# One kernel, five edits: half b's query clamps on GpSimd, residual sums folded into the last layer's centring products, the up matrix loaded last, a shorter opening for half a, and new order tables

## The chip, the cores and the metric

The kernel runs on all 8 cores of one Trainium2 chip. Every core computes the same program on its own part of the tokens; nothing is exchanged between cores. The time is the device time of the slowest core in microseconds (us). Engines are named as in the profile: PE is TensorE, DVE is VectorE, ACT is ScalarE, POOL is GpSimd, SP is the queue that issues the DMA transfers.

## The reference

The input is two sequences of 1024 tokens with 128 channels. After a first layer norm it goes through eight layers of a linear attention without softmax, and, beside them, through a mixture of 32 experts (top 4, in 4 of 8 groups) with a shared expert. Per layer:

```python
Q  = elu(x @ Wq + bq) + 1                    # 16 heads of 64: 1024 columns
Kf = elu(x @ Wk + bk) + 1
V  = x @ Wv + bv
KV, sumK = sum_s(Kf * V), sum_s(Kf)          # elementwise, over the tokens
att = Q * KV / (Q * sumK + 1e-6)
y = gelu(att @ Wo + bo)
x = layer_norm(y + residual)                 # first norm
h = gelu(gelu(x @ W1 + b1) @ W2 + b2)
x = layer_norm(h + residual)                 # second norm, the next layer's state
```

The result is x + s * silu(mixture), with x the input and s the layers' output.

## The kernel before

**Tiling.** A core holds one whole sequence, transposed: 128 channels on the partitions, 1024 tokens along the row, in two halves, a and b, of 512. Its own 256 tokens come first, and the last layer makes queries, norms and the small network for these alone. The 1024 attention columns are 8 blocks of 128, so a step is called for instance `q:3_b`: the query product of block 3 for half b. Every product for q, k and v is split into three (upper and lower parts of the state and of the weights: `state_h`, `state_l`, `w_h`, `w_l`), and lands in one of 8 banks of 128x512.

**A block on its way.** For keys: product (`k`), exponential on ScalarE (`exp_k`), the curve elu+1 with a sum over tokens on VectorE (`phi_k`), the product with v and its sum (`kv`, behind the product `v`). For queries: product (`q`), `exp_q` on ScalarE, then a clamp to integer steps on VectorE (`curve_q`, line 690: minimum with 1, times 2^24, written as int32 in place), `phi_q` on VectorE, then a logarithm (`lnphi`) and a tanh (`tanh`) on ScalarE, which stand for the quotient. Queries live in a ring of 20 buffers. `sums`, `half`, `lnc` and `mean` make the per-column constants; `scale_wo:0` and `scale_wo:1` (line 736) scale the output matrix with them, four blocks each. Then come the output products (`out`), `wsum` on GpSimd, the product `const` and `bias_y` for the constant part, and `gelu_y`.

**Norms.** `sum1` adds the residual on VectorE, `centre1` is a product with the centring matrix, `square1` a square on ScalarE, `var1` a product that averages, `ln_var1` and `rstd1` are on ScalarE, `norm1` on VectorE. `mid_hi` and `mid_lo` split the result, `up` and `down` are the small network with `hidden` and `gelu_down` on ScalarE, and `sum2` to `norm2` is the second norm. `state_hi` and `state_lo` (lines 847 and 851) split the new state, on which the next layer's products wait. Half b's norms use split products (`y_hi`, `y_lo`, `sq_hi`, `sq_lo`).

**Function tables.** ScalarE's functions lie in two tables, one for exponential and logarithm, one for tanh and gelu; `use` loads the other one where a step needs it.

**Between the layers.** The next layer's weights are scaled and split by VectorE (`upper_q`, `split_q`, `upper_u` and so on) and GpSimd (`split_v`, `split_u`). `pair_up` to `pair_product` compute the experts two at a time, three pairs per layer, in whatever room is left.

**What sets the order.** Tables of step names: `PE_ORDER`, `ACT_ORDER`, `DVE_ORDER`, `POOL_ORDER` for a cycle (one per layer), `PE_LAST` and the like for the last layer, and `BANK_STEPS`, which says which steps share a bank. A step with a dash belongs to the layer before. Each engine runs its list in order, and semaphores make it wait. A step that takes a bank waits for the reader of the step that had the bank before it.

**The opening.** `statistics`, `normalise` and the transposes of the tokens come ahead of layer 0, together with the first weights' splitting; TensorE runs products of no use (`keep_busy`, `WARM`) while it waits.

## Time and profile before

| | |
|---|---|
| median of 3 runs | 604.03 us (592.78, 604.03, 604.10) |
| the profiled execution | 592.79 us, span 591.1 us |
| cores | spans 588.5 to 591.1 us, granted clock 0.990 to 0.996 |
| TensorE busy | 549.5 us, 93% |
| VectorE busy | 499.7 us, 85% |
| ScalarE busy | 518.8 us, 88% |
| GpSimd busy | 80.2 us, 14% |
| DMA | 27.79 MB, mean 47 GB/s |

The busy times lie beside each other, since the engines work side by side, and the recorded durations of neighbours on one engine overlap too. So a row's duration is longer than the distance to the next row's start where nothing waits. Times on a row are from the start of the span.

### The profile page before, as it was taken

Reading aid. Unit: us, or ns where it says so; the run is one execution under the profiler, and the core shown is the slowest. Engines: PE = TensorE matmul, PEld = TensorE weight load, DVE = VectorE, ACT = ScalarE, POOL = GpSimd, SP = SyncE. Lnnn points to the kernel's source line nnn. Section 1 sums busy time; section 2 is a strip of 40 time slices with the busy share of each in tenths; the row PEclk is TensorE's granted clock in tenths of the full one; section 3 lists DMA queues with packets and bytes.
Section 4 is the critical chain, followed back from the end, with each engine's and each line's share of the span. In section 5 each row is a group of like instructions: output and inputs, shape, how many; then the busy total and the mean of one; then the engine's idle time right before and its main releaser. Section 6 shows DMA issues by size and latency. Waiting matters only on the chain.

```text
span 591.1 us, 7431 instructions; the slowest of 8 cores (588.5 to 591.1 us)
## 1 busy us (share of the span) xinstructions
PE 549.5 (93%) x1950; PEld 354.9 (60%) x1950; DVE 499.7 (85%) x1296; ACT 518.8 (88%) x795; POOL 80.2 (14%) x149
## 2 busy tenths in 40 slices
PE   5899998999989999899998999989999899999985
PEld 5575445764557645576455764657746577465873
DVE  6899589995799958999589995899958999589962
ACT  2799888899988999889998899988999889998584
POOL 2500013001230011200113001130010300104000
PEclk7999999999999999999999999999999999999998
DMA  7260005000032000500005000050000510030000
GB/s 221 58 225 22 16 0 143 2 18 19 0 65 108 18 18 2 140 30 19 18 1 167 4 19 18 1 139 32 17 20 1 125 45 0 2 120 18 2 0 11
DMA packets 15610, 27.79 MB, mean 47 GB/s; under 512 B 2320, under 2 KB 4816, under 8 KB 15312
## 3 DMA queue, kind: packets, MB, share of 16 engines
q1 hardware_dynamic: 15424, 27.21, 15.9%
q8 instruction: 16, 0.26, 0.2%
q14 instruction: 26, 0.21, 0.1%
q10 hardware_dynamic: 144, 0.10, 0.1%
HBM read 27.14 MB, written 0.16 MB: 46 GB/s over the span
## 4 chain that ended last, share of the span: by engine, by line
DVE 46%; PE 29%; issue 15%; ACT 9%; DMA 1%; DVEq 0%; ACTq 0%
PE bank L1147 14%; DVE phi_k L675 11%; DVE query L696 8%; DVE phi_k L684 7%; DVE query L690 4%; ACT L897 2%; PE bank L1218 2%; DVE state L828 2%; PE bank L1176 1%; PE bank L1206 1%; ACT query L982 1%; PE bank L1200 1%; PE bank L1196 1%; PE bank L1188 1%; PE bank L1197 1%
## 5 line engine op out<-in xcount | busy, mean ns | idle before, releaser
L1147 PE MATMUL bank<-query,wo_scaled 128*128 128x512 f32 (+1 forms) x240 | 107.3, 583 | 2.5 <-issue 2.0
L957 ACT ACTIVATE phi_k<-bank,bias_k_steps 128x512 int32<-128x512 f32 x128 | 87.4, 692 | 24.6 <-PE bank L1110 24.3
L897 ACT ACT_TABLE_LOAD x76 | 97.5, 1283 | 1.4
L675 DVE SCALAR_TENSOR_TENSOR phi_k<-bank,bias_k,phi_k 128x512 f32<-128x512 f32 x128 | 93.7, 745 | 2.7 <-ACT phi_k L957 2.7
L964 ACT ACTIVATE query<-bank,table_f 128x512 f32<-128x512 f32 (+1 forms) x120 | 79.3, 674 | 11.2 <-PE bank L1110 10.4
L696 DVE SCALAR_TENSOR_TENSOR query<-bank,bias_q,query 128x512 f32<-128x512 f32 (+1 forms) x120 | 85.5, 727 | 0.2
L684 DVE CUSTOM_DVE_ANT_0 phi_k<-phi_k,bank 128x512 f32<-128x512 f32 x128 | 85.0, 682 | 0.0
L1147 PEld LDWEIGHTS bank<-query,wo_scaled 128*128 128x128 f32 x240 | 44.2, 190 | 50.9 <-issue 38.7
L982 ACT ACTIVATE query<-query,half_ln_c 128x512 f32<-128x512 f32 (+1 forms) x120 | 74.3, 696 | 0.4 <-DVE half_ln_c L711 0.3
L969 ACT ACTIVATE query<-query 128x512 f32<-128x512 f32 (+1 forms) x120 | 69.9, 614 | 0.1
L1104 PE MATMUL bank<-state_h,wk_h 128*128 128x512 f32 x128 | 53.1, 415 | 11.1 <-DVE state_h L847 6.9
L1033 POOL TENSOR_TENSOR wv_l<-raw_v,wv_h 128x128 fp32r<-128x128 f32 x64 | 37.3, 618 | 160.2 <-DVE wv_h L864 159.7
L1104 PE MATMUL bank<-state_h,wq_h 128*128 128x512 f32 (+1 forms) x120 | 47.3, 394 | 7.0 <-ACT y L1022 5.2
L828 DVE SCALAR_TENSOR_TENSOR mid<-bank,table_g,y 128x512 f32<-128x512 f32 (+1 forms) x15 | 11.0, 733 | 50.2 <-ACT y L1027 50.2
L1206 PE MATMUL bank<-hidden,ff 128*128 128x512 f32 (+1 forms) x120 | 53.4, 578 | 0.0
L1110 PE MATMUL bank<-state_l,wk_h 128*128 128x512 f32 x128 | 51.6, 403 | 0.9
L1104 PE MATMUL bank<-state_h,wv_h 128*128 128x512 f32 x128 | 51.8, 405 | 0.6
L1105 PE MATMUL bank<-state_h,wk_l 128*128 128x512 f32 x128 | 50.8, 397 | 0.0
L1105 PE MATMUL bank<-state_h,wv_l 128*128 128x512 f32 x128 | 50.6, 395 | 0.0
L1110 PE MATMUL bank<-state_l,wv_h 128*128 128x512 f32 x128 | 50.6, 395 | 0.0
L690 DVE TENSOR_SCALAR query<-query 128x512 int32<-128x512 f32 (+1 forms) x120 | 50.1, 419 | 0.0
L1085 POOL TENSOR_TENSOR wo_scaled_sum<-wo_scaled 128x512 f32<-128x512 f32 x7 | 9.0, 1281 | 284.3 <-DVE wo_scaled L736 284.3
(178 smaller groups left out, 1011.1 us busy)
## 6 DMA issues: line engine op xcount, KB each, us to landing
raw_k<-in_wqkv SPq DMA_DIRECT2D x16, 256.0 KB, 6.1
raw_q<-in_wqkv SPq DMA_DIRECT2D x16, 256.0 KB, 6.8
raw_v<-in_wqkv SPq DMA_DIRECT2D x16, 256.0 KB, 6.5
wo<-in_wo SPq DMA_DIRECT2D x16, 256.0 KB, 2.7
w<-in_w SPq DMA_DIRECT2D x1, 2176.0 KB, 12.8
up<-in_ff SPq DMA_DIRECT2D x8, 256.0 KB, 3.1
ff<-in_ff SPq DMA_DIRECT2D x8, 256.0 KB, 6.7
spread<-weight_columns SPq DMA_DIRECT2D x10, 192.0 KB, 4.9
```

The source lines that it names most:

```text
L675: v.scalar_tensor_tensor(out=place, in0=bank_of("k", b, h)[:, :], scalar=bias_k1[:, layer, b:b + 1], in1=place.bitcast(I32), op0=ALU.add, ...
L684: v.tensor_tensor_reduce(place[:, :], place[:, :], bank_of("v", b, h)[:, :], 1.0, 0.0, ALU.mult, ALU.add, part_kv[:, h, b:b + 1]).then_inc ...
L690: v.tensor_scalar(place.bitcast(I32), place, 1.0, Q_STEPS, ALU.min, ALU.mult)\
L696: v.scalar_tensor_tensor(out=place, in0=bank_of("q", b, h)[:, 0:n], scalar=bias_q1[:, layer, b:b + 1], in1=place.bitcast(I32), op0=ALU.add ...
L897: sc.preload_act_table_set(name)
L957: sc.activation(phi_k[u % RING_K][:, :].bitcast(I32), bank_of("k", b, h)[:, :], ACT.Exp, scale=1.0 / K_STEPS, bias=bias_k_steps[:, layer, ...
L964: sc.activation(query[u % RING_Q][:, 0:n], bank_of("q", b, h)[:, 0:n], ACT.Exp, scale=1.0 / Q_STEPS, bias=table_f[:, layer, 0, b:b + 1]).t ...
L982: sc.activation(query[u % RING_Q][:, 0:n], query[u % RING_Q][:, 0:n], ACT.Tanh, scale=0.5, bias=half_c[:, b:b + 1]).then_inc(tanh_done, 1)
L1104: pe.matmul(o, w_h[m][g][:, cols], state_h[:, at], start=True, stop=False)
L1105: pe.matmul(o, w_l[m][g][:, cols], state_h[:, at], start=False, stop=False)
L1110: pe.matmul(o, w_h[m][g][:, cols], state_l[:, at], start=False, stop=True).then_inc(ready, 1)
L1147: pe.matmul(bank_of(kind, 0, h)[:, 0:n], wg[:, b, :], query[u % RING_Q][:, 0:n], start=(b == 0), stop=(b == CB - 1)).then_inc(out_done[h], 1)
```

## The change

Five edits, the last of them new tables for the order.

1. The clamp `curve_q` of half b goes from VectorE to GpSimd in the seven full layers; in the last layer all eight of its clamps (256 wide) go there. The ring of queries grows from 20 to 22.
2. In the last layer the residual isn't added by `sum1` and `sum2`. New products `pre1` and `pre2` put the centred residual (from `state_h` and `state_l`, and from `y_h` and `y_l`) into the bank, and `centre1`, `centre2` add the centred new part to it.
3. On SP, the load of the next up matrix is issued last in a layer, and `split_u` and `upper_u` move in the tables.
4. Ahead of layer 0 only half a is opened; half b's statistics, norm, transposes and copies run between the first steps. TensorE's warm-up grows. The loads come in the order k, v, q of the first group, then of the second.
5. The tables and `BANK_STEPS` are new. `pair_up:2` for instance stands between `v:5_b` and `v:6_b`, ahead of the output products, where it stood behind `out:2_a`.

```diff
-            RING_K, RING_Q = 7, 20
+            RING_K, RING_Q = 7, 22
...
-            WARM = (10, 4)
+            WARM = (36, 14)
+            TURN_STEP = 8
...
+            def sum_in_bank(layer, h):
+
+                return layer == LAST and h == 0
...
             PE_ORDER = """
...
+                k:1_b v:5_a k:2_b k:3_b q:4_b v:6_a k:4_b v:7_a k:5_b v:0_b k:6_b q:5_b k:7_b q:6_b q:7_b v:1_b v:2_b v:3_b
+                v:4_b v:5_b pair_up:2- v:6_b v:7_b pair_spread:1 out:0_a out:1_a out:2_a out:3_a out:4_a out:5_a out:6_a
...
             POOL_ORDER = """
-                split_v:1- split_u- wsum split_v:0
+                curve_q:0_b curve_q:1_b curve_q:2_b curve_q:3_b curve_q:4_b curve_q:5_b curve_q:6_b curve_q:7_b wsum
+                split_v:0 split_u- split_v:1
...
-                for m in (1, 0, 2):
-                    for g in range(2):
+                sp.dma_start(table_f[:, :, :, :], t["table_f"]).then_inc(table_f_in, 16)
+                for g in range(2):
+                    for m in (1, 2, 0):
                         load_projection(sp, 0, m, g)
...
-                    if layer < LAST:
-                        sp.wait_ge(up_split, layer + 1)
-                        load_up(sp, layer + 1)
...
                     load_ff2(layer)
+                    if layer < LAST:
+                        sp.wait_ge(up_split, layer + 1)
+                        load_up(sp, layer + 1)
...
                 statistics(0)
+                normalise(0)
                 bias_tables()
+                split_query_weights(0)
+                state_lower_part(0)
                 statistics(1)
-                normalise(0)
-                normalise(1)
-                state_lower_part(0)
-                split_query_weights(0)
-                late_opening = {3: (split_query_weights, 1), 6: (state_lower_part, 1)}
+                late_opening = {4: (normalise, 1), 8: (split_query_weights, 1), 12: (state_lower_part, 1)}
...
                 for kind, layer, h, b in steps(POOL_ORDER, POOL_LAST):
+                    if kind == "curve_q":
+                        u = unit(layer, h, b)
+                        pool.wait_ge(exp_q_done, u + 1)
+                        place = query[u % RING_Q][:, 0:N]
+                        pool.tensor_scalar(place.bitcast(I32), place, 1.0, Q_STEPS, ALU.min, ALU.mult)\
+                            .then_inc(curve_done[h], 1)
...
+                turn(0)
+                keep_busy(WARM[1])
+                for at_step, fill in enumerate(steps(PE_ORDER, PE_LAST)):
+                    if at_step == TURN_STEP:
+                        turn(1)
...
+                    elif kind in ("pre1", "pre2"):
+
+                        at = tokens(layer, h)
+                        o = bank_of(kind, None, h)[:, 0:width(layer)]
+                        wait_bank(pe, fill)
+                        if kind == "pre1":
+                            upper, lower = state_h, state_l
+                            at_least(pe, state_upper[h], layer)
+                        else:
+                            upper, lower = y_h, y_l
+                            pe.wait_ge(mid_upper[h], layer + 1)
+                        pe.matmul(o, centre_r[:, :], upper[:, at], start=True, stop=False)
...
+                        ins = pe.matmul(o, centre_r[:, :], lower[:, at], start=False, stop=False)
```

What the tables do to the order is seen at three places. The first is VectorE in a middle layer, from the last step of `mean:0` to past `scale_wo:0`. L684/L695 (before/after) is `kv`, L690 the clamp, L696/L710 `phi_q`, L736/L750 `scale_wo`. Before:

```order
L724 SCALAR_TENSOR_TENSOR half_mean_v<-ratio,half_bv 128x4
L696 SCALAR_TENSOR_TENSOR query19<-bank5,bias_q1,query19 128x512
L736 TENSOR_TENSOR wo_scaled<-wo0,half_mean_v 128x512
L690 TENSOR_SCALAR query0<-query0 128x512
L684 ISA phi_k5,part_kv<-phi_k5,bank6 128x512
L684 ISA part_kv 128x1
L696 SCALAR_TENSOR_TENSOR query0<-bank2,bias_q1,query0 128x512
L684 ISA phi_k6,part_kv<-phi_k6,bank1 128x512
L684 ISA part_kv 128x1
L690 TENSOR_SCALAR query1<-query1 128x512
```

After:

```order
L738 SCALAR_TENSOR_TENSOR half_mean_v<-ratio,half_bv 128x4
L710 SCALAR_TENSOR_TENSOR query17<-bank7,bias_q1,query17 128x512
L695 ISA phi_k4,part_kv<-phi_k4,bank4 128x512
L695 ISA part_kv 128x1
L750 TENSOR_TENSOR wo_scaled<-wo0,half_mean_v 128x512
L695 ISA phi_k5,part_kv<-phi_k5,bank0 128x512
L695 ISA part_kv 128x1
L695 ISA phi_k6,part_kv<-phi_k6,bank5 128x512
L695 ISA part_kv 128x1
L695 ISA phi_k0,part_kv<-phi_k0,bank1 128x512
```

The clamps behind the first scaling are gone. One `kv` stands between `mean:0` and the scaling now (it stood ahead of `mean:0`), and the `phi_q` beside it is that of block 5 of half b, where it was that of block 3.

The second place is ScalarE in the same layer, from `lnc` to the first norm (L982/L1002 is `tanh`, L969/L989 `lnphi`, L1000/L1020 `gelu_y`, L1014/L1034 `square1`). Before:

```order
L976 ACTIVATE ln_c<-guard 128x4
L897 ACT_TABLE_LOAD
L982 ACTIVATE query<-query,half_ln_c 128x512 x11
L897 ACT_TABLE_LOAD
L969 ACTIVATE query<-query 128x512 x5
L897 ACT_TABLE_LOAD
L982 ACTIVATE query<-query,half_ln_c 128x512
L1000 ACTIVATE y<-bank,bias_y 128x512
L982 ACTIVATE query<-query,half_ln_c 128x512 x4
L1014 ACTIVATE y<-bank 128x512
L897 ACT_TABLE_LOAD
```

After:

```order
L996 ACTIVATE ln_c<-guard 128x4 x2
L920 ACT_TABLE_LOAD
L1002 ACTIVATE query<-query,half_ln_c 128x512 x9
L920 ACT_TABLE_LOAD
L989 ACTIVATE query<-query 128x512 x3
L920 ACT_TABLE_LOAD
L1002 ACTIVATE query<-query,half_ln_c 128x512 x2
L1020 ACTIVATE y<-bank,bias_y 128x512
L1002 ACTIVATE query<-query,half_ln_c 128x512 x4
L1034 ACTIVATE y<-bank 128x512
L1002 ACTIVATE query<-query,half_ln_c 128x512
L920 ACT_TABLE_LOAD
```

Three `lnphi` stand between the tanhs where five stood, and `gelu_y` of half a comes behind eleven tanhs instead of twelve.

The third place is GpSimd's queue in a middle layer (L1085/L1115 is `wsum`, L1033/L1053 the splits, L1089 the clamp). Before:

```order
L1085 TENSOR_TENSOR wo_scaled_sum<-wo_scaled 128x512
L1085 TENSOR_TENSOR wo_scaled_sum<-wo_scaled_sum 128x256
L1085 TENSOR_TENSOR wo_scaled_sum<-wo_scaled_sum 128x128
L1033 TENSOR_TENSOR wv_l<-raw_v,wv_h 128x128 x8
L1033 TENSOR_TENSOR up_l<-up,up_h 128x128 x4
```

After:

```order
L1089 TENSOR_SCALAR query<-query 128x512 x8
L1115 TENSOR_TENSOR wo_scaled_sum<-wo_scaled 128x512
L1115 TENSOR_TENSOR wo_scaled_sum<-wo_scaled_sum 128x256
L1115 TENSOR_TENSOR wo_scaled_sum<-wo_scaled_sum 128x128
L1053 TENSOR_TENSOR wv_l<-raw_v,wv_h 128x128 x4
L1053 TENSOR_TENSOR up_l<-up,up_h 128x128 x4
L1053 TENSOR_TENSOR wv_l<-raw_v,wv_h 128x128 x4
```

Eight clamps stand ahead of `wsum`, and the split of the up matrix stands between the two splits of the value weights.

## Rows read from the trace of the kernel before

**Rows 1.** one cycle in the windows view: us, each engine's busy us (instructions)

```profile
282.00:356.00 74.00, 70.84 (x246) 44.87 (x245) 64.49 (x160) 68.28 (x104) 9.45 (x15) 1.00 0.14 42
```

**Rows 2.** timeline, VectorE, S, N, S: start us, us, engine, line, operation

```profile
277.08 0.68 DVE L736 TENSOR_TENSOR wo_scaled<-wo,half_mean_v 128x512 f32<-128x512 f32 x1
...
312.22 0.73 DVE L828 SCALAR_TENSOR_TENSOR state<-bank,table_g,y 128x512 f32<-128x512 f32 x1
...
351.40 0.68 DVE L736 TENSOR_TENSOR wo_scaled<-wo,half_mean_v 128x512 f32<-128x512 f32 x1
```

**Rows 3.** timeline, VectorE in the projections of layer 3, GpSimd idle

```profile
248.65 0.48 DVE L847 TENSOR_SCALAR state_h<-state,table_g 128x512 fp32r<-128x512 f32 x1
...
250.05 0.75 DVE L696 SCALAR_TENSOR_TENSOR query<-bank,bias_q,query 128x512 f32<-128x512 f32 x1
250.71 0.74 DVE L675 SCALAR_TENSOR_TENSOR phi_k<-bank,bias_k,phi_k 128x512 f32<-128x512 f32 x1
...
252.04 0.42 DVE L690 TENSOR_SCALAR query<-query 128x512 int32<-128x512 f32 x1
252.37 0.68 DVE L684 CUSTOM_DVE_ANT_0 phi_k<-phi_k,bank 128x512 f32<-128x512 f32 x1
```

**Rows 4.** timeline, ScalarE from the first tanh to the next layer's exp_k

```profile
274.75 6.85 ACT L982 ACTIVATE query<-query,half_ln_c 128x512 f32<-128x512 f32 x11
...
282.92 2.71 ACT L969 ACTIVATE query<-query 128x512 f32<-128x512 f32 x5
...
305.46 2.10 ACT L1005 ACTIVATE hidden<-bank,table_g 128x512 f32<-128x512 f32 x3 [0.23 <-PE bank L1200]
307.89 0.60 ACT L1014 ACTIVATE y<-bank 128x512 f32<-128x512 f32 x1 [0.33 <-PE bank L1176]
...
310.58 0.69 ACT L1022 ACTIVATE y<-bank,ln_eps 128x512 f32<-128x512 f32 x1
...
315.25 0.69 ACT L957 ACTIVATE phi_k<-bank,bias_k_steps 128x512 int32<-128x512 f32 x1
```

**Rows 5.** GpSimd, groups by line and shape: xcount | busy us, mean ns

```profile
L1085 POOL TENSOR_TENSOR wo_scaled_sum<-wo_scaled 128x512 f32<-128x512 f32 x7 | 9.0, 1281 | 284.3 <-DVE wo_scaled L736 284.3
...
L1061 POOL CAST up_h<-up 128x512 fp32r<-128x512 f32 x1 | 0.6, 613 | 0.0
```

**Rows 6.** timeline, GpSimd's sum and VectorE's phi_q beside it

```profile
282.82 1.28 POOL L1085 TENSOR_TENSOR wo_scaled_sum<-wo_scaled 128x512 f32<-128x512 f32 x1 [42.20 <-DVE wo_scaled L736]
...
282.66 2.06 DVE L696 SCALAR_TENSOR_TENSOR query<-bank,bias_q,query 128x512 f32<-128x512 f32 x3
```

**Rows 7.** one line's instructions, the clamp: duration ns min/median/max

```profile
L690 DVE TENSOR_SCALAR query<-query x120: 282/420/682, 17.8 to 567.3; 128x512 int32<-128x512 f32 x112, 128x256 int32<-128x256 f32 x8
```

**Rows 8.** timeline, VectorE one layer earlier, GpSimd's splits beside it

```profile
238.66 0.79 DVE L847 TENSOR_SCALAR state_h<-state,table_g 128x512 fp32r<-128x512 f32 x1
...
240.23 0.94 DVE L794 SCALAR_TENSOR_TENSOR y<-mid,table_g,y 128x512 f32<-128x512 f32 x1
...
242.27 0.74 DVE L675 SCALAR_TENSOR_TENSOR phi_k<-bank,bias_k,phi_k 128x512 f32<-128x512 f32 x1
```

**Rows 9.** timeline, ScalarE in the last layer's norms

```profile
574.22 1.28 ACT L897 ACT_TABLE_LOAD   x1
575.57 0.39 ACT L1014 ACTIVATE y<-bank 128x256 f32<-128x256 f32 x1
...
583.00 1.28 ACT L897 ACT_TABLE_LOAD   x1
```

**Rows 10.** TensorE's warm-up, its clock (behind busy us), VectorE's first phi_k

```profile
2.58 2.93 PE L1115 MATMUL bank<-average 128*128 128x128 f32 x12 [2.58 <-POOL tie L1050]
...
5.30 1.11 PE L1115 MATMUL bank<-average 128*128 128x128 f32 x8
...
10.40:15.30 4.90, 4.89 (x20) 0.50 0.76 242
...
17.11 0.75 DVE L675 SCALAR_TENSOR_TENSOR phi_k<-bank,bias_k,phi_k 128x512 f32<-128x512 f32 x1 [2.71 <-ACT phi_k L957]
```

180 lines of the change are left out of this document (98 added, 82 removed), and 16 rows, old and new, of the table BANK_STEPS.

## Prediction

> **What bounds the kernel now.** I read the cores' spans first (all eight within 588.5 to 591.1 us), then the busy shares of one whole cycle, then VectorE, ScalarE and TensorE in order of time through it. The profiled execution took 592.79 us with a span of 591.1, so 1.7 us lie outside the span. My sum is made against 592.79. The median of the three runs shown, 604.03, lies 11.24 above it and the lowest, 592.78, on it; the forecast is for executions like the profiled one.
>
> One middle cycle has TensorE busy 70.84 us of 74, ScalarE 68.28, VectorE 64.49 [rows 1]: no engine has much room, so the question is which of them ends each stretch. I cut the cycle at two events. S is the start of the first scaling of the output matrix on VectorE (`scale_wo:0`, after which the output products begin), N the start of half a's second norm (`norm2_a`, after which the next layer's projections begin). S is at 277.08 and 351.40, N at 312.22 [rows 2]: a cycle is 74.32 us, 35.14 from S to N and 39.18 from N to the next S.
>
> From N to S VectorE works without a gap: an operation takes as long as the distance to the next, 0.66 us for a `phi_q`, 0.33 for a clamp (`curve_q`), since the recorded 0.75 and 0.42 overlap [rows 3]. TensorE starts late in this stretch because VectorE empties its banks late. From S to N ScalarE has hardly a gap: from the first tanh at 274.75 to the logarithm at 310.58 it waits twice, 0.23 and 0.33 us [rows 4]. TensorE is nearly full there too.
>
> **The clamps, seven layers.** 56 clamps leave VectorE, 8 per layer, each worth 0.33 us there [rows 3]: 2.64 us a layer, 18.5 us in all. That is the tempting number, and most of it is not on the path. Ahead of S stood 12 of the 16 clamps, and now stand 8: 4 x 0.33 = 1.32 us less. But the new table puts `phi_q:4_b` and `phi_q:5_b` ahead of S too (14 `phi_q` where 12 stood): 2 x 0.66 = 1.32 us more. The sum up to S is unchanged. The other four clamps leave the stretch from the first to the second scaling and from there to the half-a norm, where VectorE has time to spare. What the earlier `phi_q` buy is on ScalarE: 3 logarithms (`lnphi`) instead of 5 stand between the tanhs, and each is 2.71 / 5 = 0.54 us [rows 4]. So S to N shrinks by 2 x 0.54 = 1.08 us, plus at most the two waits, 0.56. I take 1.5 of this 1.1 to 1.65: TensorE's own stretch shrinks by more (below), so it will not hold ScalarE back. The number of table loads in the cycle stays at ten.
>
> A clamp on GpSimd is not in this trace. The nearest rows are GpSimd's one-input cast of the same size, 0.61 us, and its two-input sum of that size, 1.28 us [rows 5]. I take 0.8, nearer to the cast, since a clamp has one input. Neither end matters for the sum, since the wait is covered: from `phi_q:0_b` to `phi_q:4_b` VectorE has 4 `phi_q`, 6 `phi_k` and 3 `kv`, about 8.5 us at the spacings of [rows 3] (0.66 each; `kv` at 0.6, its recorded 0.68 less the same overlap), while GpSimd makes 4 more clamps, and the first has some 2 us of lead. Up to 2.1 us per clamp it hides. The Trainium skill (GPSIMD Engine Reference, Elementwise — side-by-side cycle accounting) measures 769 ns for a 512-element one-input loop, and with it the sum would be the same.
>
> Does GpSimd at work slow VectorE? While GpSimd ran its sum from 282.82 for 1.28 us, three `phi_q` ran from 282.66 for 2.06 us: 2 x 0.66 + 0.74, just as without it [rows 3, 6]. `phi_k` and `kv` have the same kinds of operands, one from a bank and one not. A clamp on VectorE can suffer: the median is 420 ns, the longest 682 [rows 7]. The new table issues all of half a's clamps before `phi_q:0_b`, so at most one per layer meets a clamp of GpSimd, 0.26 us; I book 0.
>
> **Up matrix last.** GpSimd's splits ran over N: with them `state_h` took 0.79 us and the sum of half b's residual 0.94, without them `state_h` 0.48 [rows 3, 8]. In the new queue of GpSimd the splits end before N (behind the clamps and `wsum`), so this handoff loses some 0.8 us of work on VectorE. But the next thing needs ScalarE: `exp_k:0_a` starts at 315.25 and takes 0.69 [rows 4], so its result is there at N + 3.72, whatever VectorE does, and by then two table loads and `gelu_down_b` have passed. In the layer before, `phi_k:0_a` started at 242.27, which is N + 4.37, with that layer's N a cycle before 312.22, at 237.90 [rows 8]. So only about 0.4 us of the 0.8 are gained per layer. On SP the load of the up matrix moves behind seven others and behind `down_ready`; it is needed only at `upper_u` near the end of the next cycle, tens of us later, and the loads of `wo` queued behind it have a cycle as well. Nothing.
>
> **Pair products.** `pair_up:2` moves ahead of the output products, where TensorE waits for VectorE anyway. It takes 0.86 us off TensorE from S to N, and with it TensorE follows ScalarE. No separate gain.
>
> **The last layer.** Two residual sums leave VectorE, about 0.48 us each, and four short products are added inside TensorE's waits. I book nothing: the next step, ScalarE's square, stands behind a table load from 574.22 for 1.28 us and starts at 575.57, so it would start at 575.5 without the sum as well; the second square stands behind the load from 583.00, which ends at 584.28 [rows 9]. There are two more table loads in this layer (79 instead of 77 in all), 2.6 us of ScalarE, while TensorE is bound there by its own work. The clamps (0.2 us each at this width) leave a VectorE that bounds nothing. The experts' products all stand behind `var1_a` now, which costs some 0.3 us after the norm; the better handoff gives 0.3. Sum 0, with 2 either way.
>
> **The opening.** TensorE's warm-up grows from 20 records to 72. In the trace 12 take 2.93 us and the next 8 together 1.11, with the tail of the last in it, so some 0.11 each [rows 10]. From 2.58 on that makes 2.6 + 60 x 0.11, until about 11.9, where the transposes of half a began near 10.4. Then come 28 records more, 3.1 us: `k:0_a` at about 15.5. It runs at the full clock then: in the old trace TensorE was granted 0.50 (1.2 GHz) from 10.4 to 15.3, after an idle time [rows 10]. What counts is VectorE's first `phi_k`, at 17.11 in the old [rows 10]: it moves only to about 17.2, since ScalarE no longer copies half b's state and the second weights between `k:0_a` and `exp_k:0_a`. Behind it stand 1.6 us more of norm steps for half b, and 4 clamps less against 2 `phi_q` more. The 1.6 us are partly paid by clamps that the splits slow less. Together +0.7 us at the first S.
>
> **Sum.** Opening +0.7; S to N in layer 0, where VectorE has routing steps mixed in and I grant only the logarithms, -1.0; S to N in layers 1 to 6, 6 x -1.5 = -9.0; six handoffs x -0.4 = -2.4; last layer 0. That is -11.7: 592.8 - 11.7 = 581.1, told as 581, 2.0% less.
>
> **Rivals.** (1) The new order brings waits of its own: it has less slack, since ScalarE, TensorE and VectorE all lie within some 0.3 us of each other at half a's centring and at the first up products. Two waits of 0.5 us more per cycle return 7 us: 588. For it: the old order has only two waits, of 0.23 and 0.33, where it was nearly full [rows 4]. (2) Further gain: TensorE had 74 - 70.84 = 3.2 us idle per cycle [rows 1]. If the handoff gives its whole 0.8 and S to N the whole 1.65, that is 0.55 x 6 = 3.3 more; with an even opening (0.7) and 2 us from the last layer it is 575. (3) The shared port. If clamps on GpSimd meet half a's clamps on VectorE throughout, 8 x 0.26 = 2.1 us per layer come back [rows 7]: 581 + 7 x 2.1 = 595.8. Against it stands the order, above. The Trainium skill (Perfetto Trace Analysis, Optimizing Scalar/DVE Operations) warns that moving work between GpSimd and VectorE might not help, because the two share a port. The spacing of `phi_q` in [rows 6] does not bear this out for the work that stands beside the clamps. (4) Slower: a clamp that writes integers could be slow on GpSimd. Beyond 2.1 us per clamp, `phi_q:4_b` waits for five of them, 5 us per layer for each us more. At 2.8 us per clamp it is 581 + 7 x 3.5 = 605.5, slower by over 2%; at 3, 612. Against it: no row of GpSimd of this size is over 1.28 us [rows 5]. (5) That it does not do what it says: for the residual sums this is my forecast (0), for the clamps I see no way.
>
> **How the numbers follow.** Forecast, 576 to 586: 0.58. Rival 1, 586 to 594: 0.21. Rival 2, 571 to 576: 0.09. Rival 3: 0.06. Rival 4: 0.04. The rest, 0.02, is a stall that I don't see. The range 573 to 595 leaves out a third of rival 2 and rivals 3 and 4, some 0.15. A measurement of this kernel tells about 2% from no change, 12 us: the line is at 580.9, through the middle of the forecast. Faster by over 2%: a little over half of the forecast's mass and rival 2, 0.42. Within 2%: 0.51. Slower: 0.07.
>
> **What would show it.** Right: about 0.8 us per clamp on GpSimd; a cycle of about 72.4 between scalings; no wait of `phi_q` for GpSimd; `state_h` for half a at 0.48; VectorE's idle time per cycle up by over 2 us, nearly all between S and N; `square1_a` in the last layer still right behind its table load; first `phi_k` near 17.2. Wrong: a `phi_q` that waits for GpSimd, `phi_k` or `kv` over 0.75, a centring product that waits in each cycle, or a cycle under 71.5.

## The result, and the profile after

The changed kernel takes 586.18 us (median of four runs, 585.89 to 586.75). Its ratio to the kernel before is 0.9889 (95% interval 0.9866 to 0.9913): 1.1% less, where 581.0 and 2.0% less were forecast. The profiled execution took 586.75 us with a span of 585.0 (591.1 before). So 6.1 us of span were gained, and 11.7 were forecast. In some runs the cores of one die, or of both, run at a lower clock throughout; ratios leave these runs out, and where a program has no other run, its cores 0 to 3 are read, which kept the clock.

The page of the changed kernel, busy us and share of the span by engine:

```profile
PE 555.1 (95%) x2026; PEld 360.9 (62%) x2026; DVE 477.1 (82%) x1230; ACT 519.3 (89%) x797; POOL 184.7 (32%) x213
```

VectorE lost 22.6 us of work, GpSimd got 104.5. One cycle, in the windows view (the columns of [rows 1]):

```profile
382.00:454.80 72.80, 70.86 (x247) 44.75 (x247) 61.86 (x152) 68.22 (x104) 23.40 (x23) 1.00 0.17 43
```

It answers to [rows 1]: 72.8 instead of 74.3, TensorE's work the same. The two cuts of the prediction, S, N and S, in the timeline of VectorE:

```profile
348.30 0.69 DVE L750 TENSOR_TENSOR wo_scaled<-wo,half_mean_v 128x512 f32<-128x512 f32 x1
...
381.99 0.75 DVE L847 SCALAR_TENSOR_TENSOR state<-bank,table_g,y 128x512 f32<-128x512 f32 x1 [2.58 <-ACT y L1047]
...
421.13 0.69 DVE L750 TENSOR_TENSOR wo_scaled<-wo,half_mean_v 128x512 f32<-128x512 f32 x1
```

Against [rows 2], S to N is 33.69 (35.14 before) and N to S 39.14 (39.18). Read off in the same way for all layers, on the slowest core of each kernel:

| stretch | before | after | measured | forecast |
|---|---|---|---|---|
| start to first S | 52.23 | 55.36 | +3.1 | +0.7 |
| S to N, layer 0 | 36.96 | 35.62 | -1.3 | -1.0 |
| S to N, layers 1 to 6 | 210.5 | 201.9 | -8.6 | -9.0 |
| N to S, six times | 235.5 | 234.8 | -0.8 | -2.4 |
| last N to the end | 55.9 | 57.4 | +1.5 | 0 |
| sum | | | -6.1 | -11.7 |

**S to N.** ScalarE's wait ahead of half a's second square, one cycle earlier, and then ScalarE from the first tanh on, answering to [rows 4]: three logarithms where five stood.

```profile
377.91 0.60 ACT L1034 ACTIVATE y<-bank 128x512 f32<-128x512 f32 x1 [0.37 <-PE bank L1227]
...
418.86 5.62 ACT L1002 ACTIVATE query<-query,half_ln_c 128x512 f32<-128x512 f32 x9
...
425.80 1.67 ACT L989 ACTIVATE query<-query 128x512 f32<-128x512 f32 x3
```

A cycle has 1.45 us less from S to N. Two logarithms less are 1.04 of it (2.71 - 1.67). ScalarE's two waits, which the forecast let shrink from 0.23 and 0.33 us, are 0.34 and 0.37 now. Another 0.26 was gained right ahead of N, where the forecast looked for nothing. Before, ScalarE's root was done at 311.93, but VectorE was still at another step and began N at 312.22 [rows 2]:

```profile
311.43 0.86 DVE L767 SCALAR_TENSOR_TENSOR expert_hidden<-bank,b,expert_hidden 128x256 f32<-128x256 f32 x2
```

Now VectorE waits 2.58 us for the root, as the row of N above shows, and begins at once. The last 0.15 us are open.

**N to S.** VectorE behind N, and the steps `sums` (L717 and L720, `guard`) just ahead of S; then GpSimd's clamps there:

```profile
382.77 0.49 DVE L870 TENSOR_SCALAR state_h<-state,table_g 128x512 fp32r<-128x512 f32 x1
...
385.99 0.75 DVE L686 SCALAR_TENSOR_TENSOR phi_k<-bank,bias_k,phi_k 128x512 f32<-128x512 f32 x1
...
416.31 0.43 DVE L720 TENSOR_SCALAR guard<-sum_k 128x4 f32<-128x4 f32 x1
416.38 0.35 DVE L717 TENSOR_TENSOR sum_k<-part_k 128x4 f32<-128x4 f32 x1
416.79 0.52 DVE L720 TENSOR_SCALAR guard<-sum_k 128x4 f32<-128x4 f32 x1
417.23 0.67 DVE L695 CUSTOM_DVE_ANT_0 phi_k<-phi_k,bank 128x512 f32<-128x512 f32 x1
```

```profile
401.09 7.58 POOL L1089 TENSOR_SCALAR query<-query 128x512 int32<-128x512 f32 x4 [27.72 <-ACT query L984]
409.70 1.92 POOL L1089 TENSOR_SCALAR query<-query 128x512 int32<-128x512 f32 x1 [1.03 <-ACT query L984]
414.79 5.69 POOL L1089 TENSOR_SCALAR query<-query 128x512 int32<-128x512 f32 x3 [3.17 <-ACT query L984]
```

The first `phi_k` starts at N + 4.00; before it was N + 4.37 [rows 8]. That gain of 0.4 was forecast, and it is there. But from `phi_k` to S the stretch grew from 34.81 to 35.14, although VectorE has no gap in it: clamps -1.45 and two more `phi_q` +1.33 (forecast -1.32 and +1.32), `sums` +0.58 (1.12 instead of 0.54), and some -0.14 of small differences. A `guard` of 128x4 takes 0.17 alone; here it takes 0.43 and 0.52, and a clamp of GpSimd runs beside it.

A clamp on GpSimd takes 1.92 us (least 1.916, most 1.926, 56 of them), not 0.8.

**The opening.** TensorE, then VectorE's first `phi_k`, answering to [rows 10]:

```profile
2.57 9.93 PE L1145 MATMUL bank<-average 128*128 128x128 f32 x72 [2.57 <-POOL tie L1070]
12.34 0.60 PE L1153 MATMUL bank<-ident,w 128*128 128x128 f32 x4
12.78 3.29 PE L1145 MATMUL bank<-average 128*128 128x128 f32 x28
15.82 0.48 PE L1134 MATMUL bank<-state_h,wk_h 128*128 128x512 f32 x1
```

```profile
6.21 1.32 DVE L563 TENSOR_SCALAR w<-w,moments,rstd 128x128 f32<-128x128 f32 x4
...
17.70 0.75 DVE L686 SCALAR_TENSOR_TENSOR phi_k<-bank,bias_k,phi_k 128x512 f32<-128x512 f32 x1 [1.81 <-ACT phi_k L977]
```

VectorE had normed half a by 7.53. Its transposes (L1153) began at 12.34, behind 72 records of the warm-up.

**The last layer.** ScalarE as in [rows 9], TensorE's experts' products (L1292), and TensorE's clock (the number behind the busy time and count) in two windows:

```profile
566.45 1.28 ACT L920 ACT_TABLE_LOAD   x1
567.74 0.39 ACT L1034 ACTIVATE y<-bank 128x256 f32<-128x256 f32 x1
```

```profile
568.27 0.67 PE L1239 MATMUL bank<-y,average 128*128 128x256 f32 x2 [1.09 <-ACT y L1034]
568.78 4.44 PE L1292 MATMUL bank<-expert_hidden,w 128*128 128x256 f32 x12
572.87 0.47 PE L1247 MATMUL bank<-y_h,up_h 128*128 128x256 f32 x1
```

```profile
566.00:568.90 2.90, 1.33 (x5) 0.91 (x6) 0.00 (x0) 2.10 (x3) 0.00 (x0) 1.00 0.01 3
568.90:573.30 4.40, 4.40 (x16) 3.54 (x15) 1.32 (x3) 2.22 (x4) 0.00 (x0) 0.61 0.00 0
```

The square does start right behind its table load. But TensorE, busy for 1.33 of 2.9 us around the norm, went on at a granted clock of 0.5 (1.2 GHz) from 569.2 to some 572.5, so that twelve records took 4.4 us; at the full clock, in the run with the old opening below, the same twelve take 2.75. The up products waited for them. Two of the eight cores, 2 and 7, kept the clock at 1.00 and have the shortest spans:

```profile
core 2: 583.3 us, clock 0.997
...
core 5: 585.0 us, clock 0.992
...
core 7: 583.4 us, clock 0.997
```

What sets these two apart isn't shown: in the same 2.9 us their TensorE was busy for 1.27 and 1.23 us, no more than on the cores whose clock fell.

The last layer's +1.5 has two parts. From N to the last S it is 31.24 us where it was 30.28, on all eight cores. From there to the end it is 26.18 where it was 25.59 (the slowest core of each), and 24.3 to 24.4 on the two cores that kept the clock. Ahead of that S ScalarE has five table loads now, 1.28 us each, where it had two, and behind the second and third VectorE waits 0.23 and 0.43 us for an `exp_k`; no run tested this part.

### The profile page after: what moved, and what is told of

It is laid out like the page before. It is cut to its first block and busy times, and to the rows that moved or that the text cites. A ratio compares the mean times of both kernels' runs of the same rounds, so it can differ in the third digit from the quotient of the medians.

```text
span 585.0 us, 7584 instructions; the slowest of 8 cores (583.3 to 585.0 us)
## 1 busy us (share of the span) xinstructions
PE 555.1 (95%) x2026; PEld 360.9 (62%) x2026; DVE 477.1 (82%) x1230; ACT 519.3 (89%) x797; POOL 184.7 (32%) x213
## 5 line engine op out<-in xcount | busy, mean ns | idle before, releaser
L1089 POOL TENSOR_SCALAR query<-query 128x512 int32<-128x512 f32 x56 | 106.4, 1921 | 200.6 <-ACT query L984 200.6
L1180 PE MATMUL bank<-query,wo_scaled 128*128 128x512 f32 (+1 forms) x240 | 105.7, 583 | 1.7 <-issue 1.6
L984 ACT ACTIVATE query<-bank,table_f 128x512 f32<-128x512 f32 (+1 forms) x120 | 78.5, 675 | 11.2 <-PE bank L1140 11.1
L710 DVE SCALAR_TENSOR_TENSOR query<-bank,bias_q,query 128x512 f32<-128x512 f32 (+1 forms) x120 | 86.6, 733 | 0.3 <-POOL query L1101 0.3
L695 DVE CUSTOM_DVE_ANT_0 phi_k<-phi_k,bank 128x512 f32<-128x512 f32 x128 | 85.4, 683 | 0.1
L1002 ACT ACTIVATE query<-query,half_ln_c 128x512 f32<-128x512 f32 (+1 forms) x120 | 75.1, 696 | 0.2
L989 ACT ACTIVATE query<-query 128x512 f32<-128x512 f32 (+1 forms) x120 | 68.8, 613 | 1.8 <-DVE query L710 1.7
L1053 POOL TENSOR_TENSOR wv_l<-raw_v,wv_h 128x128 fp32r<-128x128 f32 x64 | 27.7, 464 | 99.1 <-DVE wv_h L887 92.2
L1134 PE MATMUL bank<-state_h,wk_h 128*128 128x512 f32 x128 | 51.9, 405 | 5.7 <-DVE state_h L870 3.2
L1134 PE MATMUL bank<-state_h,wq_h 128*128 128x512 f32 (+1 forms) x120 | 48.9, 408 | 6.7 <-DVE query L710 6.3
L1140 PE MATMUL bank<-state_l,wq_h 128*128 128x512 f32 (+1 forms) x120 | 46.5, 388 | 0.0
L1135 PE MATMUL bank<-state_h,wq_l 128*128 128x512 f32 (+1 forms) x120 | 46.5, 388 | 0.0
```

Of the source, the lines that this page charges most:

```text
L695: v.tensor_tensor_reduce(place[:, :], place[:, :], bank_of("v", b, h)[:, :], 1.0, 0.0, ALU.mult, ALU.add, part_kv[:, h, b:b + 1]).then_inc ...
L710: v.scalar_tensor_tensor(out=place, in0=bank_of("q", b, h)[:, 0:n], scalar=bias_q1[:, layer, b:b + 1], in1=place.bitcast(I32), op0=ALU.add ...
L984: sc.activation(query[u % RING_Q][:, 0:n], bank_of("q", b, h)[:, 0:n], ACT.Exp, scale=1.0 / Q_STEPS, bias=table_f[:, layer, 0, b:b + 1]).t ...
L1002: sc.activation(query[u % RING_Q][:, 0:n], query[u % RING_Q][:, 0:n], ACT.Tanh, scale=0.5, bias=half_c[:, b:b + 1]).then_inc(tanh_done, 1)
L1089: pool.tensor_scalar(place.bitcast(I32), place, 1.0, Q_STEPS, ALU.min, ALU.mult)\
L1134: pe.matmul(o, w_h[m][g][:, cols], state_h[:, at], start=True, stop=False)
```

## The experiments

Ratios are to the kernel before, with their 95% intervals; the changed kernel has 0.9889.

**Shorter warm-up.**

```diff
-            WARM = (36, 14)
+            WARM = (15, 14)
```

> The changed kernel with one number changed: the first part of TensorE's warm-up is 30 records instead of 72 (36 becomes 15), the second stays at 28. In the changed kernel VectorE's normed half a was ready by 7.5 us, but TensorE's 72 records of warm-up ran from 2.57 to 12.5, so the transposes began at 12.34 and k:0_a at 15.82. Theory: the warm-up itself delays the first products. With 30 records it ends near 7.6; the transposes run then, the second part ends near 11.5, and k:0_a starts at about 12, when the splits of the weights are there (9.6 to 11.9). The first scaling S comes 2 to 3.5 us earlier than 55.36 and the kernel takes 583 to 584.5. Rival: the start of VectorE's work is bound by loads and by ScalarE, or the clock falls in the pauses: S moves by less than 0.7 us.

Ratio 0.9817 (0.9787 to 0.9847), spans 578.5 to 581.3. `k:0_a` at 12.35, first `phi_k` at 14.22, first S at 51.95 on the slowest core, the cycle unchanged. TensorE in this run:

```profile
2.57 6.45 PE L1145 MATMUL bank<-average 128*128 128x128 f32 x30 [2.57 <-POOL tie L1070]
8.87 0.60 PE L1153 MATMUL bank<-ident,w 128*128 128x128 f32 x4
9.30 3.29 PE L1145 MATMUL bank<-average 128*128 128x128 f32 x28
12.35 0.48 PE L1134 MATMUL bank<-state_h,wk_h 128*128 128x512 f32 x1
```

The length of the warm-up alone cost 3.4 us, and the clock lost nothing by its shortening: it was granted at 1.00 from 2.5 to 20 us. The distance from the first `phi_k` to S stays at 37.7.

**The old opening under the new tables.** All opening edits were taken back: load order, warm-up, place of half b's steps on all engines.

```diff
-                    for m in (1, 2, 0):
...
+                for m in (1, 0, 2):
...
+                statistics(1)
+                normalise(0)
+                normalise(1)
...
-                late_opening = {4: (normalise, 1), 8: (split_query_weights, 1), 12: (state_lower_part, 1)}
+                late_opening = {3: (split_query_weights, 1), 6: (state_lower_part, 1)}
```

> The changed kernel with the opening of the kernel before: its load order, warm-up 20 and 8 records, both halves turned ahead of layer 0, norm steps of both halves ahead, the new tables kept. Theory (the new opening as a whole costs, since half b's norm steps, 2.4 us on VectorE, moved behind the first phi_k): the first phi_k back near 17.1, the distance from it to S shrinks from 37.66 by some 2.3, S near 52.5 to 53, kernel 583 to 584. Rival (only the later splits and loads under the new tables matter, or the clock at half speed up to 15.3 us costs as much as the norm steps): S at 55 or later, kernel 586 or more.

Ratio 0.9855 (0.9837 to 0.9873); first `phi_k` at 16.88 and S at 54.13 on the slowest core. Neither expectation holds: the distance is 37.3, though the norm steps are out of it. The new tables call for the value product third, and in the old load order its weights come last:

```profile
19.41 0.47 PE L1136 MATMUL bank<-state_h,wv_h 128*128 128x512 f32 x1 [4.02 <-POOL wv_l L1055]
```

TensorE waits 4.0 us for them and is then granted half its clock, 0.50 from 21 to 24 us. From the first `phi_k` to S the norm steps are gone (-2.4 against the changed kernel), and the eight clamps, with the waits ahead of them, take 2.0 more. So this run mixes a gain and a new loss, and does not price the opening.

**Half b's norm in VectorE's pause** (on top of the shorter warm-up).

```diff
-                split_query_weights(0)
-                state_lower_part(0)
                 statistics(1)
+                state_lower_part(0)
+                split_query_weights(0)
+                normalise(1)
...
-                late_opening = {4: (normalise, 1), 8: (split_query_weights, 1), 12: (state_lower_part, 1)}
+                late_opening = {8: (split_query_weights, 1), 12: (state_lower_part, 1)}
```

> The run with the short warm-up (first S at 51.95, first phi_k at 14.22), and in addition half b's statistics and norm steps on VectorE stand ahead of layer 0, in the pause that VectorE has there from 8.5 to 10.7 us while it waits for a weight load, with half a's lower state part ahead of the query weights; ScalarE makes half b's root before layer 0. Theory (half b's norm steps, 2.4 us behind the first phi_k, are the largest part of the loss in the opening): the first phi_k stays at 14 to 14.5, the distance from it to S falls from 37.7 to about 35.3, first S at 49.3 to 50, kernel 2 to 2.5 us shorter than with the short warm-up alone, 579. Rival (TensorE or ScalarE holds that stretch, since half b's transposes come no earlier): distance above 37.

Read on cores 0 to 3, here and in the run compared with: first `phi_k` at 14.0 to 14.4, distance to S 35.4 to 35.6 (37.64 to 37.66 with the short warm-up alone), S at 49.45 to 49.91 (50.95 to 51.99). The steps of half b's norm cost 2.1 us where the changed kernel has them.

**Five logarithms again.**

```diff
-                lnphi:3_b exp_k:4_b exp_k:5_b exp_k:6_b lnphi:4_b exp_q:5_b
+                exp_k:4_b exp_k:5_b exp_k:6_b exp_q:5_b
...
-                tanh:7_a tanh:0_b lnphi:5_b lnphi:6_b
+                tanh:7_a tanh:0_b lnphi:3_b lnphi:4_b lnphi:5_b lnphi:6_b
```

> The changed kernel with two logarithms moved in ScalarE's table from ahead of the first tanh to between the tanhs, so that five stand there as in the kernel before (three in the changed one). Nothing else is changed. Theory (S to N is ScalarE's time, a logarithm is 0.54 there): S to N grows by 1.0 to 1.1 in each of seven layers, N to S stays, kernel 7 to 7.7 us longer, 593.5 to 594.5. Rival (TensorE or VectorE bound S to N in the changed kernel, so ScalarE has slack): S to N grows by under 0.3, kernel under 588.5.

Ratio 1.0002 (0.9992 to 1.0012), span 592.1: the whole gain of the change is gone. The cycle grew by 1.03, what two logarithms take: S to N by 0.82, less than expected, and N to S by 0.21, where nothing was expected. In the trace the five are back, and take what [rows 4] had:

```profile
430.93 2.71 ACT L989 ACTIVATE query<-query 128x512 f32<-128x512 f32 x5
```

**The clamps back on VectorE.**

```diff
-                phi_q:7_a phi_k:5_a phi_q:0_b
+                phi_q:7_a phi_k:5_a curve_q:0_b phi_q:0_b
...
-                curve_q:0_b curve_q:1_b curve_q:2_b curve_q:3_b curve_q:4_b curve_q:5_b curve_q:6_b curve_q:7_b wsum
+                wsum
```

> The changed kernel with half b's query clamps back on VectorE, each directly ahead of its phi_q; GpSimd does none in the full layers. Tables otherwise the same: 14 phi_q stay ahead of S, and 14 clamps with them (8 in the changed kernel). Theory (VectorE is the bound from N to S): N to S grows by 6 x 0.33 = 2.0 us, less about 0.5 if the steps sums and guard, which took 1.12 us beside a clamp on GpSimd and 0.54 in the kernel before, return to 0.54; S to N stays. Kernel longer by 7 x 1.5 = 10.5 us, 596 to 598, all of the gain and more gone. If sums and guard stay at 1.1 with GpSimd idle, it is their place directly behind phi_k that costs, and not GpSimd: 7 x 2.0 = 14 us, 600. Rival (the clamps' leaving was worth little, TensorE holds N to S): under 590.

Ratio 1.0274 (1.0255 to 1.0294), more than expected. N to S is 41.42 (+2.28): six clamps +2.74, not 2.0, since each stands directly ahead of the `phi_q` that reads it, and then the distance is 0.45 instead of 0.33; `sums` -0.51. S to N grew too, by 0.83, with only two of the clamps in it: ScalarE's logarithms behind S wait for a late `phi_q`:

```profile
444.96 0.63 ACT L989 ACTIVATE query<-query 128x512 f32<-128x512 f32 x1 [0.36 <-DVE query L710]
446.38 0.63 ACT L989 ACTIVATE query<-query 128x512 f32<-128x512 f32 x1 [0.78 <-DVE query L710]
```

Both guards stand where the changed kernel has them. With GpSimd idle they are short:

```profile
435.04 0.17 DVE L720 TENSOR_SCALAR guard<-sum_k 128x4 f32<-128x4 f32 x1
435.12 0.16 DVE L717 TENSOR_TENSOR sum_k<-part_k 128x4 f32<-128x4 f32 x1
435.31 0.17 DVE L720 TENSOR_SCALAR guard<-sum_k 128x4 f32<-128x4 f32 x1
```

So it is not their place behind `phi_k` that slows them, it is the clamp.

**One of the `sums` moved away.**

```diff
-                kv:0_b phi_k:4_b phi_k:5_b phi_k:6_b phi_k:7_b sums:0 sums:1
+                kv:0_b sums:0 phi_k:4_b phi_k:5_b phi_k:6_b phi_k:7_b sums:1
```

> The changed kernel with one step moved in VectorE's cycle: sums:0 stands behind kv:0_b, ahead of phi_k:4_b, as in the kernel before, where GpSimd has a pause between its clamps; sums:1 stays directly behind phi_k:7_b. In the changed kernel both stood together beside a clamp of GpSimd and took 1.12 us (guard 0.43 and 0.52 each, 0.17 before). In the run with the clamps back on VectorE, guard took 0.17 in the same place. Theory (a clamp on GpSimd slows guard, an operation with both operands in SBUF): guard of sums:0 takes 0.17, that of sums:1 stays above 0.4, N to S shrinks by about 0.3 in each of seven layers, kernel 2 us shorter. Rival (it is the chain of short dependent steps that costs): both shrink, 0.5 per layer, 3.5 us. Null: TensorE or ScalarE sets N to S by now and it does not move.

Ratio 0.9887 (0.9871 to 0.9902), N to S 39.13: nothing. The guard that moved takes 0.17, the other one 0.59, and VectorE reaches the same clamp's start a little earlier to wait a little longer: in both kernels the last guard ends 0.64 us after that start.

**Three clamps of half a on GpSimd as well.**

```diff
...
-                curve_q:0_b curve_q:1_b curve_q:2_b curve_q:3_b curve_q:4_b curve_q:5_b curve_q:6_b curve_q:7_b wsum
+                curve_q:3_a curve_q:5_a curve_q:6_a curve_q:0_b curve_q:1_b curve_q:2_b curve_q:3_b curve_q:4_b curve_q:5_b curve_q:6_b curve_q:7_b wsum
...
```

> The changed kernel with three more clamps on GpSimd: those of blocks 3, 5 and 6 of half a, ahead of its eight of half b. Theory (VectorE sets N to S, and GpSimd stands idle for 27 us ahead of its first clamp, so that these are hidden; phi_q:3_a, 5_a and 6_a come 2.5 to 5 us after their exponential, more than the 1.92 us of a clamp): 3 x 0.33 = 1.0 us less on VectorE, N to S 38.1 to 38.5, kernel 4 to 7 us shorter. Rival: phi_q:3_b started only 0.26 us after its clamp in the changed kernel, so GpSimd is the next bound in this stretch: VectorE waits for it and N to S shrinks by 0.3 or less.

Ratio 0.9976 (0.9966 to 0.9986): slower than the changed kernel. N to S is 39.32. VectorE waits for no clamp in that stretch, so the rival's reason is wrong as well. The work that stayed on VectorE got slower beside GpSimd, with both sides in SBUF: two clamps and `state_h` (0.42 and 0.49 alone).

```profile
398.40 0.78 DVE L877 TENSOR_SCALAR state_h<-state,table_g 128x512 fp32r<-128x512 f32 x1
...
400.43 0.83 DVE L703 TENSOR_SCALAR query<-query 128x512 int32<-128x512 f32 x1
```

The three clamps took 1.0 us off and these gave 1.2 back (distances 0.75 and 0.78 for 0.33, and 0.31 on `state_h`). The first S came at 59.17, 3.8 us later: the first `phi_k` 0.7, and from there VectorE waits 2.24 us for a clamp and 0.86 for an `exp_q`. GpSimd began that clamp at 30.96, behind the splits of the first weights in its queue.

**What GpSimd's operations cost.**

```diff
...
+                            for out_, ops in ((spare, (0.0, 1.0, ALU.max, ALU.min)), (spare, (0.5, None, ALU.mult)),
+                                              (spare, None), (spare.bitcast(I32), (Q_STEPS, None, ALU.mult)),
+                                              (spare.bitcast(I32), None)):
...
```

> The changed kernel with five measuring operations added on GpSimd in each cycle, in its idle time behind split_v:1, all 128x512, in place in the buffer of the output matrix's sum, which is free there: a two-step minimum and maximum written as f32, a one-step multiplication written as f32, a copy, a one-step multiplication written as int32, a copy written as int32. They leave the outputs as they are. Theory A (the second arithmetic step costs): the two-step operation in f32 is near 1.9 us and the one-step ones near 1.0. Theory B (writing integers costs): f32 results of either kind are near 0.6 to 1.0, int32 ones near 1.9. The copy is expected near the 0.6 us of the old cast. The kernel's time may grow by up to 2 us, where they stand beside VectorE's norm steps.

```profile
448.68 1.93 POOL L1108 TENSOR_SCALAR wo_scaled_sum<-wo_scaled_sum 128x512 f32<-128x512 f32 x1
...
450.69 1.62 POOL L1108 TENSOR_SCALAR wo_scaled_sum<-wo_scaled_sum 128x512 f32<-128x512 f32 x1
...
452.38 0.61 POOL L1110 COPY wo_scaled_sum<-wo_scaled_sum 128x512 f32<-128x512 f32 x1
453.07 1.49 POOL L1108 TENSOR_SCALAR wo_scaled_sum<-wo_scaled_sum 128x512 int32<-128x512 f32 x1
454.63 0.61 POOL L1110 CAST wo_scaled_sum<-wo_scaled_sum 128x512 int32<-128x512 f32 x1
```

Two steps of arithmetic take 1.93, one takes 1.5 to 1.6, a copy or a cast 0.61. In the first two of the seven cycles the integer multiplication took 2.10 and 1.97, and the copy 0.65 and 0.74; why is open. In the other five writing integers costs nothing. Both theories miss in part: any arithmetic costs 0.9 more than a copy, and the second step 0.3 to 0.4.

**A slower clamp.** A copy of 0.61 us ahead of each clamp on GpSimd, 2.55 us together.

```diff
+                        pool.tensor_copy(wg_sum[:, :, :], wg_sum[:, :, :]).then_inc(try_done, 1)
...
                         pool.tensor_scalar(place.bitcast(I32), place, 1.0, Q_STEPS, ALU.min, ALU.mult)\
```

> The changed kernel with a copy of 128x512 (0.61 us, into a buffer that is free) ahead of each clamp on GpSimd, so that one costs some 2.55 us instead of 1.92. Theory (1.92 us was near the edge: phi_q:3_b began 0.26 us after its clamp had ended, and a run of four clamps stands before it; limit 1.92 + 0.26 / 4 = 1.99 there): phi_q:3_b waits for (2.55 - 1.99) x 4 = 2.2 us, and 4_b no more than that; cycle 2 to 3 us longer, kernel 599 to 607. Rival (VectorE's waits are taken up by slack behind S): cycle under 1 us longer.

On cores 0 to 3 the cycle is 74.30 (+1.55, between what theory and rival expected), spans 594.5 to 596.9. VectorE now waits for GpSimd three times, 1.72 us in all:

```profile
415.19 0.75 DVE L711 SCALAR_TENSOR_TENSOR query<-bank,bias_q,query 128x512 f32<-128x512 f32 x1 [0.28 <-POOL query L1096]
417.63 0.75 DVE L711 SCALAR_TENSOR_TENSOR query<-bank,bias_q,query 128x512 f32<-128x512 f32 x1 [0.42 <-POOL query L1096]
420.07 0.75 DVE L711 SCALAR_TENSOR_TENSOR query<-bank,bias_q,query 128x512 f32<-128x512 f32 x1 [1.02 <-POOL query L1096]
```

So 1.92 us lay just under the edge: in the changed kernel `phi_q:3_b` starts 0.26 us after its clamp ends, the fourth in a row.

**GpSimd's clamps behind `guard`, and behind `mean`.** First one wait, then two.

```diff
+                        if b >= 5:
+                            pool.wait_ge(guard_done, 2 * layer + 2)
```

> The changed kernel with one wait added on GpSimd: its clamps of blocks 5, 6 and 7 of half b wait until VectorE has done guard of both groups (about 416.6 in the cycle where the first of the three began at 414.79). Phi_q:5_b needs its clamp only at 419.86. Moving sums:0 away from the clamps did nothing (N to S 39.13): the wait went over to the other guard, 0.50. Theory (VectorE sets N to S, and guard is held up by the clamp that runs beside it): both guards at 0.17, N to S 38.5 to 38.7, 0.5 less in each of six cycles and in layer 0, kernel 3 to 3.5 us shorter. Rival (TensorE sets N to S, VectorE only follows): 39.1 as before, and a wait appears on VectorE elsewhere. Second rival: phi_q:5_b waits for its clamp, which now ends at 418.6 or later; then N to S gains less than 0.2.

On cores 0 to 3: both guards 0.17, the cycle 72.56 instead of 72.75. The stall went on to the next step of this kind, where another clamp begins:

```profile
418.57 0.60 DVE L731 TENSOR_TENSOR sum_kv<-part_kv 128x4 f32<-128x4 f32 x1
```

```diff
+                        if b == 5:
+                            pool.wait_ge(guard_done, 2 * layer + 2)
+                        if b == 6:
+                            pool.wait_ge(mean_done, 2 * layer + 1)
```

> The changed kernel with two waits added on GpSimd: the clamp of block 5 of half b waits for both guards, that of block 6 (and with it 7) for mean:0. In the run where 5, 6 and 7 only waited for guard, both guards fell to 0.17, but the first step of mean:0, at the moment when the next clamp began on GpSimd, took 0.60 instead of 0.16; the cycle was 72.56 (undisturbed cores) against 72.75. Theory (a short SBUF-to-SBUF step of VectorE is held up where a clamp of GpSimd starts beside it; VectorE sets N to S): none of guard, sum_kv is held up, N to S another 0.4 shorter, cycle 72.1 to 72.2, kernel 3.5 to 4.5 us shorter than the changed one, 582. Rival (TensorE holds the cycle at about 72.5, its projections following one another without a gap): cycle stays at 72.5.

Ratio 0.9811 (0.9791 to 0.9831). The cycle is 72.20 to 72.26 on all cores, N to S 38.65, and none of the steps is held up:

```profile
414.78 0.17 DVE L720 TENSOR_SCALAR guard<-sum_k 128x4 f32<-128x4 f32 x1
414.85 0.15 DVE L717 TENSOR_TENSOR sum_k<-part_k 128x4 f32<-128x4 f32 x1
415.04 0.17 DVE L720 TENSOR_SCALAR guard<-sum_k 128x4 f32<-128x4 f32 x1
```

Two waits, put on the engine that is not the bound, gave back 0.5 us a cycle. TensorE did not hold this stretch. The slowest core's span is 4.4 us shorter than in the changed kernel, of which 3.4 lie between the first and the last S. The first S came 0.7 later, and 1.8 lie behind the last S, since all eight cores kept the clock there; the two waits are not shown to have a part in that.

**One group of experts' products between the norm's products, and the residual back.**

```diff
-                out:7_a pre1_a centre1_a var1_a experts_out:5 experts_out:6
+                out:7_a pre1_a centre1_a experts_out:5 var1_a experts_out:6
```

> The changed kernel with one step moved in the last layer's TensorE table: experts_out:5 stands between centre1_a and var1_a again, as in the kernel before; experts_out:6 and 7 stay behind var1_a. In the changed kernel TensorE was busy 1.3 of 2.9 us from 566.0 to 568.9, and then, in 6 of 8 cores, its granted clock was 0.5 for the twelve records of experts_out, which took 4.28 us instead of 2.6; the first up product began at 573.2, though VectorE had its input ready at 571.3. The two cores that kept 1.00 (2 and 7) have the shortest spans, 583.3 and 583.4 against 584.4 to 585.0. Theory: with four products in the wait for the square, the clock stays at 1.00 on all cores and four fewer stand behind the norm; the up products start 1.5 to 2 us earlier, kernel 583.2 to 583.8. Rival (the extra time of the last layer comes from the products pre1 and pre2 or from the table loads): under 0.4 us, all cores still near 584.5.

Ratio 0.9877 (0.9859 to 0.9894). From the last S to the end it is 24.0 to 24.3 us on every core; in the changed kernel 24.3 to 24.4 on two and 25.8 to 26.2 on six. The first S came 0.3 to 1.5 later in this run, core by core, so the total shows little. Of the changed kernel and the eight programs with its last layer that can be read on all cores, 27 of 72 cores fell to the longer value. With one group between, here and in the last run below, none of 16 did, and none of the four that can be read in the next one. So the shorter way is open with either order. Since two of those nine programs had no core fall either, it is likely but not shown that the moved group is what kept the clock.

```diff
...
-                return layer == LAST and h == 0
+                return False
...
-                mid_lo_a gate norm2_a
+                mid_lo_a gate sum2_a norm2_a
...
```

> The run with experts_out:5 between the products, and in addition the last layer's residual back as sum1 and sum2 on VectorE, without the products pre1 and pre2. Compared with that run (585.83; from the last S to the end 24.0 to 24.3 us on every core). Theory (the prediction's: the squares stand behind a table load that ends 0.7 us after the sum, so the edit is worth nothing): last S to end within 0.3 us of 24.1. Rival (with the sum, 0.48 us, and its handoff ahead of each centring product, and two of them): up to 1 us longer.

From the last S to the end 24.3 to 24.4 on cores 0 to 3, against 24.0 to 24.2 on the same cores. Core by core the products `pre1` and `pre2` gain 0.1 to 0.45 us. Cores of one program lie up to 0.3 apart there (24.1 to 24.4 in the run with both waits), so this is near the 0 that was forecast and hardly clear of it.

**All of it together:** shorter warm-up, half b's norm in the pause, one group between, both waits on GpSimd.

> All that the runs pointed to, on the changed kernel: the short warm-up (-3.4 to -4), half b's norm steps in VectorE's pause (-2.0), experts_out:5 between the products of the last norm (-1.8 on the cores whose clock fell), the clamps of blocks 5 to 7 clear of guard and mean (-3.5 to -4.5). If they add up, 10.7 to 12.3 less than 586: 574 to 575.5, ratio to the kernel before 0.967 to 0.970. Rival (the gains overlap, or the clock falls in another place): 577 or more.

Ratio 0.9697 (0.9677 to 0.9716), 575.4 to 575.7 us, 3.0% less than before. First S at 47.8 to 48.8, cycle 72.28, last S to the end 24.0 to 24.3. On the slowest core that is -6.6 at the first S, -2.7 from there to the last S and -1.9 behind it, against the changed kernel: -11.2 (585.0 to 573.8). One by one the edits had shown -3.4, -2.1 and -0.5 at the first S, -3.4 from there to the last S and -1.8 at the end, 11.2 as well. Stretch by stretch they differ by up to 0.7, so they nearly add up. The 1.9 at the end compare with a core whose clock fell.

## Why the prediction was wrong

Of the 5.6 us that did not come, 2.4 lie in the opening, 1.6 between N and S and 1.5 in the last layer.

**Right in size, and partly by luck: S to N.** This was the largest term, -9.0 in six layers, and -8.6 came. The two logarithms are what was forecast of them: 1.04 us in the trace, and 1.03 in the cycle when they were put back. The forecast took 1.5 a layer, counting on ScalarE's two waits for the rest. These did not shrink; 0.26 came instead from VectorE's being free at N, and 0.15 is open. One sentence beside it does not hold in the new order: that the clamps behind S lie where VectorE has time to spare. With two of them back in it, S to N grew by 0.83.

**Right, with a wrong price: the clamp.** 0.8 us was taken and 1.28 the upper bound; it is 1.92. The bounds came from a cast and a two-input sum, and neither is the form that was moved. The limit of 2.1 saved the term: it lies at about 2.0 (an estimate, 1.92 + 0.26 / 4), and [rows 6] showed no harm to `phi_q`, which holds. The Trainium skill's 769 ns for 512 elements (GPSIMD Engine Reference, Elementwise — side-by-side cycle accounting), given there as the best case of a loop, is not reached here by one-input arithmetic, which took 1.5 to 1.9 us.

**Failed: "only about 0.4 us of the 0.8 are gained per layer".** `phi_k` did start 0.37 earlier. What failed is the step behind it, "the sum up to S is unchanged": `sums` grew by 0.58, because the shared port was looked at only for half a's clamps (rival 3). The steps that met GpSimd's clamps were the small ones with both sides in SBUF. Measured, by keeping the clamps clear of them: 0.5 from each N to S and the same ahead of the first S, seven times, 3.4 us. The Trainium skill (SBUF — State Buffer, Who interferes with whom) states that operations of VectorE with two SBUF inputs, and copies and scalar operations in its two-port modes, contend with GpSimd, and that one with a single SBUF input outside these modes does not. The trace agrees on which ones can be held up: `sum_k`, with two inputs from SBUF, took up to 0.36 for 0.16, `guard`, a scalar operation, up to 0.61 for 0.17, and `phi_k`, with one, 0.75 as ever. Of a VectorE operation in a two-port mode and one of GpSimd, the Trainium skill states there that the later one is blocked until the other is done. Here it was not so for the whole of a clamp. A step that came in its first 0.12 us was done 0.62 to 0.64 us after the clamp's start, and steps issued 0.55 to 1.35 us into one, or in its last 0.2, took their usual time.

**Failed: the opening, "+0.7 us at the first S".** It was +3.1. The start of `k:0_a` was forecast well (15.5, measured 15.8), and the first `phi_k` came 0.5 later than forecast. The rest is the distance from there to S, +2.5 where the sum had +0.6: half b's norm steps took 2.40, not 1.6 (three small steps at 0.42 instead of 0.16), `sums` +0.55, and of the 1.0 that faster clamps were to pay back only 0.3 came, with another 0.3 from a faster `split_q`. The greater miss is of another kind: that the warm-up pushed the transposes from 7.5 to 12.3 was seen, but taken as given by the old 10.4. It hid 3.4 us that the rest of the new opening had won; which part of it won them isn't shown.

**Failed: the last layer, 0.** It was +1.5, within the 2 that were allowed. The residual's part was right. "Some 0.3 us" for the experts' products behind `var1_a` was really 1.8 on six cores, where they ran at half the clock. Another 0.96 came from N to the last S, which the forecast had at nothing though it named two more table loads; by what, is not shown. On the two cores that kept the clock the layer was 0.3 us shorter than before (55.6 for 55.9).

Rival 1 (new waits, 588, chance 0.21) gave a time within 2 us of the result, but not its mechanism: what was lost in the cycle is one stall, not on ScalarE or TensorE but inside VectorE's own row of work. Rival 3 had the mechanism, in another place, and at a fourth of its price. The range of 573 to 595 held the result. Of the signs that were named, `state_h` at 0.48 (0.49 measured), no `phi_q` of a middle layer waiting for GpSimd and the square behind its table load came; 0.8 us per clamp and 2 us more idle time of VectorE in a cycle (9.5 to 10.9, 1.4 more) did not.
